# Nine diagonal states instead of eight, state 1 the first of them, and gate tiles two ahead for longer

## The edit

Nine states take their input from PE instead of eight, and the set is another one: 1, 5, 7, 8, 10, 11, 13, 14, 15. The rows of B that PE picks are those of states 0, 2, 3, 4, and three rows instead of four come by DMA. ACT copies the transposed `dx` (`dxT`) one state earlier, before the decays of state 1, and the waits follow. In the expert stages gate tiles run two ahead of the up tiles until tile 5 instead of tile 3 (`CLOSE`), so the order becomes g4 u2 g5 u3 g6 u4 u5 g7 u6 instead of g4 u2 u3 g5 u4 g6 u5 g7 u6; and DVE runs `inner_low` of tile 1 after `inner_step` of tile 2 instead of before it.

```diff
--- before.py
+++ after.py
@@ -34,13 +34,13 @@
 
 NST = 8
 NDA = 8
-DIAG = (3, 5, 7, 9, 10, 12, 13, 15)
-PICK = (0, 1, 2, 4)
+DIAG = (1, 5, 7, 8, 10, 11, 13, 14, 15)
+PICK = (0, 2, 3, 4)
 BY_ROW = [n for n in range(NS) if n not in DIAG and n not in PICK]
 B_ORDER = list(PICK) + BY_ROW + list(DIAG)
 ND_SLOTS = 4
 AHEAD = 5
-DIAG_AT = (-1, 1, 3, 5, 6, 8, 9, 11)
+DIAG_AT = (-1, 1, 3, 4, 6, 7, 9, 10, 11)
 UP_AT = (13, 15)
 C_ROWS = [(0, 1), (1, 3), (4, 4), (8, 4), (12, 4)]
 LATE = 2
@@ -54,7 +54,7 @@
 ND = NPOST + 1
 PAIRS = NPOST // 2
 LAG = 2
-CLOSE = 3
+CLOSE = 5
 WT_AT = ("up", 0)
 WEIGHTS_AT = 2
 NG = 3
@@ -487,9 +487,9 @@
                 decay(n)
                 if n == 0:
                     diagonal(DIAG[0])
-                if n == 1:
                     act.wait_ge(s["m_dxt"], 1)
                     nc.scalar.copy(dxT.rearrange("p c i -> p (c i)"), bank(4)).then_inc(s["m_dxT"], 1)
+                if n == 1:
                     nc.scalar.copy(bank(6), dx[:].rearrange("p a t -> p (a t)")).then_inc(s["m_dxp"], 1)
                 if n in DIAG_AT:
                     diagonal(DIAG[DIAG_AT.index(n)])
@@ -675,9 +675,9 @@
                 return two(bank(2 + n % 4))
 
             def times_b(n):
-                if n < 2:
+                if n in PICK[0:2]:
                     dve.wait_ge(s["m_brow"], 2)
-                    row = two(bank(5))[:, n:n + 1]
+                    row = two(bank(5))[:, PICK.index(n):PICK.index(n) + 1]
                     inputs = dx[:]
                 elif n in PICK:
                     dve.wait_ge(s["m_brow2"], 2)
@@ -692,6 +692,9 @@
                 if n == 2:
 
                     dve.wait_ge(s["m_dxT"], 1)
+                if n == 3:
+
+                    dve.wait_ge(s["m_dbx"], 2)
                 if n >= 4:
                     dve.wait_ge(s["m_scan"], n - 3)
                 row = row.broadcast_to([P, IT, T])
@@ -706,6 +709,9 @@
                     dve.wait_ge(s["m_dbx"], n + 1 - sum(d < n for d in DIAG))
                 if n >= NST:
                     dve.wait_ge(s["m_sum"], n - NST + 1)
+                if n == NS - 1:
+
+                    dve.wait_ge(s["m_scan"], n - 2)
 
             def scan(n):
                 scan_ready(n)
@@ -835,10 +841,10 @@
                     norm_low(2 * q, c)
                 route(q)
                 for j in range(NP):
-                    if j in (1, 2, NPOST):
+                    if j in (1, NPOST):
                         inner_low(q, j - 1)
                     inner_step(q, j)
-                    if j > 2 and j != NPOST:
+                    if j > 1 and j != NPOST:
                         inner_low(q, j - 1)
                 inner_low(q, NP - 1)
                 combine(q)
@@ -959,10 +965,7 @@
                 i = DIAG.index(n)
                 pe.wait_ge(s["m_dxT"], 1)
                 pe.wait_ge(s["m_diag"], i + 1)
-                if n < 4:
-
-                    pe.wait_ge(s["m_dbx"], 2)
-                else:
+                if n >= 4:
                     pe.wait_ge(s["m_scan"], n - 3)
                 for it in range(IT):
                     for c in range(NC):
```

## The computation

```python
def mamba(x, norm_scale, in_w, in_b, conv_w, conv_b, xproj_w, dt_w, dt_b, A_log, D, out_w, out_b):
    xn = x * jax.lax.rsqrt(jnp.mean(x * x, axis=-1, keepdims=True) + EPS) * norm_scale
    hidden, gate = jnp.split(xn @ in_w + in_b, 2, axis=-1)          # I = 256 channels each
    xp = jnp.pad(hidden, ((0, 0), (Kk - 1, 0), (0, 0)))
    conv = silu(sum((conv_w[k] * xp[:, k:k + Tlen, :] for k in range(Kk))) + conv_b)
    xpj = conv @ xproj_w
    ts, Bm, Cm = xpj[..., :64], xpj[..., 64:80], xpj[..., 80:]      # 16 states
    delta = softplus(ts @ dt_w + dt_b)
    A = -jnp.exp(A_log)
    def step(state, inp):
        h_t, d_t, g_t, B_t, C_t = inp
        dA = jnp.exp(A[None, :, :] * d_t[:, :, None])
        new = dA * state + d_t[:, :, None] * B_t[:, None, :] * h_t[:, :, None]
        y = jnp.einsum('bin,bn->bi', new, C_t) + D * h_t
        return (new, y * g_t)
    ...
    return ssm @ out_w + out_b

def moe(hidden_states, router_w, w_gate, w_up, w_down):             # 8 experts, top 2, 352 inner
    ...
    for e in range(NUM_EXPERTS):
        w_e = jnp.sum(weights * (top_idx == e), axis=-1)
        inter = (x @ w_up[e]) * jax.nn.silu(x @ w_gate[e])
        out = out + w_e[:, None] * (inter @ w_down[e])

x = x + mamba(layernorm(x), ...)        # x is 8 x 256 x 128, one batch element per core
x = x + moe(layernorm(x), ...)
x = x + gated_attention(layernorm(x), ...)
x = x + moe(layernorm(x), ...)
```

## The kernel as it stood

| | |
|---|---|
| median of 3 runs | 114.78 us (114.46 to 116.27) |
| the profiled execution's own time | 114.53 us |
| its span on the slowest core | 112.7 us (cores 111.5 to 112.7) |
| PE / PEld busy | 104.5 (93%) / 96.1 (85%) |
| DVE / ACT / POOL busy | 86.5 (77%) / 67.2 (60%) / 58.2 (52%) |
| chain by engine | PE 58%, DVE 14%, DMA 8%, issue 7%, ACT 6%, POOL 5% |
| granted TensorE clock | 1.0 on all cores but one (0.999) |

### Its profile

One profiled execution on the slowest core, in us unless ns is written; L12 is line 12 of the kernel. 1 busy time (PEld: TensorE's weight loads), 2 busy tenths in 40 slices (PEclk: granted clock), 3 DMA queues, 4 the chain that ended last, 5 costly groups with the idle time before them and its releaser, 6 DMA issues.

```text
span 112.7 us, 2115 instructions; the slowest of 8 cores (111.5 to 112.7 us)
## 1 busy us (share of the span) xinstructions
PE 104.5 (93%) x738; PEld 96.1 (85%) x738; DVE 86.5 (77%) x188; ACT 67.2 (60%) x154; POOL 58.2 (52%) x63
## 2 busy tenths in 40 slices
PE   3999889599999999999999999989999999999991
PEld 3977668478899988799989999869979999999981
DVE  3716379999999994746798899884583679889981
ACT  4425897999999948166677740029215848765000
POOL 7209960588889995999998960031030000292000
PEclk9999999999999999999999999999999999999999
DMA  2598009785899930000199600000000018970001
GB/s 72 136 260 264 3 18 141 249 266 210 232 309 296 329 139 6 0 0 1 53 145 199 262 0 0 0 6 3 0 0 0 6 35 204 113 302 0 6 0 47
DMA packets 4794, 12.15 MB, mean 108 GB/s; under 512 B 830, under 2 KB 2607, under 8 KB 4400
## 3 DMA queue, kind: packets, MB, share of 16 engines
q1 hardware_dynamic: 4496, 11.92, 38.7%
q10 hardware_dynamic: 288, 0.09, 0.3%
HBM read 11.83 MB, written 0.18 MB: 107 GB/s over the span
## 4 chain that ended last, share of the span: by engine, by line
PE 58%; DVE 14%; DMA 8%; issue 7%; ACT 6%; POOL 5%; SPq 0%; DVEq 0%; POOLq 0%
PE ps L983 11%; PE ps L1030 7%; PE ps L1031 6%; DMA c_rows<-bc 6%; PE ps L1035 6%; PE ps L893 5%; PE ps L969 5%; ACT inner_parts L533 4%; DVE ps L790 4%; DVE share L809 4%; DVE inner_parts L794 3%; POOL st L357 2%; PE ps L1155 2%; PE ps L1021 2%; PE ps L915 2%
## 5 line engine op out<-in xcount | busy, mean ns | idle before, releaser
L357 POOL TENSOR_TENSOR st<-st,c_rows 128x512 f32<-128x512 f32 (+1 forms) x17 | 19.0, 1145 | 7.0 <-DVE st L713 7.0
L794 DVE TENSOR_TENSOR inner_parts<-ps,inner_parts 128x512 fp32r<-128x512 f32 x22 | 15.1, 688 | 3.9 <-ACT inner_parts L533 3.6
L713 DVE TENSOR_TENSOR_SCAN st<-dA_space,ps 128x512 f32<-128x512 f32 x15 | 17.4, 1203 | 0.1
L533 ACT CAST inner_parts<-ps 128x512 fp32r<-128x512 f32 x22 | 12.9, 588 | 6.4 <-DVE ps L790 6.4
L516 ACT ACTIVATE sg<-ps 128x512 f32<-128x512 f32 x22 | 13.0, 598 | 5.5 <-PE ps L1035 5.5
L983 PE MATMUL ps<-st,ident 128*128 128x256 f32 x64 | 15.9, 384 | 0.2
L377 POOL TENSOR_TENSOR sg<-sg,wt_rem 128x512 f32<-128x512 f32 x6 | 7.8, 1295 | 15.7 <-ACT sg L516 15.2
L790 DVE TENSOR_TENSOR ps<-sg,ps 128x512 f32<-128x512 f32 x22 | 14.8, 690 | 1.1 <-PE ps L1035 1.1
L465 ACT ACTIVATE dA_space<-delta,A 128x255 f32<-128x255 f32 x32 | 13.7, 493 | 0.6 <-DVE delta L665 0.6
L983 PEld LDWEIGHTS ps<-st,ident 128*128 128x128 f32 x64 | 11.3, 190 | 2.2 <-POOL st L357 1.1
L886 PE MATMUL ps<-inner_parts,down_hi 128*128 128x256 f32 x44 | 12.2, 276 | 0.0
(11 more groups left out here) (193 smaller groups left out, 254.6 us busy)
## 6 DMA issues: line engine op xcount, KB each, us to landing
wt_all<-wt SPq DMA_DIRECT2D x2, 1024.0 KB, 8.8
c_rows<-bc SPq DMA_DIRECT2D x3, 512.0 KB, 12.0
up_raw<-up_w SPq DMA_DIRECT2D x2, 704.0 KB, 15.9
down<-down_w SPq DMA_DIRECT2D x1, 1408.0 KB, 20.0
wt_rem<-wt SPq DMA_DIRECT2D x4, 288.0 KB, 4.8
gate_raw<-gate_w SPq DMA_DIRECT2D x2, 352.0 KB, 5.6
gate_raw<-gate_w SPq DMA_DIRECT2D x1, 704.0 KB, 7.5
b_rows<-bc SPq DMA_DIRECT2D x1, 512.0 KB, 10.3
```

The lines of the kernel that those rows point to most:

```text
L357: nc.gpsimd.tensor_tensor(state, state, row, ALU.mult).then_inc(s["m_mulp"], 1)
L533: nc.scalar.copy(inner_parts[:, 0, j], two(u_bank(j))).then_inc(s["f_ih"], 1)
L713: nc.vector.tensor_tensor_scan(out=out, data0=dA[:, n % NDA].rearrange(flat), data1=bank(2 + n % 4), initial=0.0, op0=ALU.mult, op1=ALU.ad ...
L794: nc.vector.tensor_tensor(inner_parts[:, 1, j], two(u_bank(j)), inner_parts[:, 0, j].bitcast(F32), ALU.subtract).then_inc(s["f_il"], 1)
```

## On the chip

Run time went up by 1.0%.

The changed kernel takes 115.62 us (median of 4 runs, 115.36 to 116.28), the kernel before in the same comparison 114.66 us: ratio 1.0104, 95% interval 1.008 to 1.0128. That is 0.9 to 1.5 us slower by the interval. Executions in which one die shows a lower granted clock and a longer span, or which lie over 1.5% above the fastest of the same kernel, are left out of every ratio, so that a ratio need not be the quotient of two medians (1.0084 here). The profiled execution took 115.36 us with a span of 113.5 us, 0.83 us and 0.8 us over those of before.

A forecast was written before the change was run, and what follows sets the result against it. The prediction took PE to set the pace in the state stage. It summed 114.78 + 0.6 (state stage) - 0.1 (expert stages) to about 115.3 us, and expected 115.2 us in a range of 114.2 to 116.0 us.

The forecast's parts named there:

- the state stage: State stage: PE sets the pace, one more input costs 0.89 us, partly filled; 0.55 to 0.7 us longer.
- DVE's product off the path: End of state stage: DVE loses a product of 0.67 us but isn't last, PE adds until 43.84 us.
- The gap that the new input was to fill: Adds of states 3 and 4 on PE: input of state 8 fills 0.19 us, perhaps another tenth.
- state 1 as first diagonal state: Start of state stage: only swaps which input is formed first; its scan may start some 0.3 us earlier.
- POOL delivers states 2 and 3 as before: State stage: scans after state 1's get their products back between them, so POOL's delivery is unchanged.
- The expert stages: Two expert stages: gate tiles 5, 6 move ahead of up tiles 3, 4; each stage gains 0 to 0.15 us.
- Low part 2: Expert stages, DVE: up tile 5 waits for it; it comes out at the same time as before.
- product 3: Expert stages, DVE: comes 0.7 us later because its up tile does.
- The other way round that the prediction named: Both expert stages: DVE sets their end, its idle 0.65 us is really saved; 1.3 us off, about 114.1 us.

## Afterwards

### Why the prediction was right about the direction and too low on the state stage

**The main cause of the loss is the ninth diagonal input on PE**, the matmuls that form the input of a state there instead of on DVE. From 25.5 us of the span to the end of the state stage PE works without a break, and an input is 0.89 us of that on the chain of waits. The time from the start of `dx` to the first output product grew from 25.29 to 26.20 us on the undisturbed cores. A ninth diagonal state alone, added to the kernel before, made it 26.19 us and the kernel 1.0084 times as long. Four idle matmuls of the same 0.89 us, with no diagonal state added, made it 26.18 us and the kernel 1.0086 times as long. PE's time alone suffices for the loss in the state stage.

**DVE's product off the path: right.** The prediction said that the 0.67 us product that DVE loses is worth nothing, since PE adds until after DVE is done. After the change DVE's last scan waits for its input (0.54 us on core 2), DVE is done there at the same time as before, and its wait for PE's adds grew from 0.83 to 1.68 us.

**The gap that the new input was to fill: wrong.** The prediction took 0.19 us off the 0.89 us, perhaps 0.3 us, because PE waited for POOL within the adds of states 3 and 4 and the input of state 8 would lie in that gap; it put the stage at 0.55 to 0.7 us longer, and 0.91 us was measured. Two things were mis-sized. First, state 1 as first diagonal state is not neutral: with eight diagonal states it costs 0.11 us (25.40 against 25.29 us). The prediction said that POOL delivers states 2 and 3 as before; POOL starts on state 3 at 8.06 instead of 7.95 us from the start of `dx`, and PE's wait in that pair of adds grows by 0.12 us. Second, a wait for POOL that is filled comes back one state later. Timeline of PE on core 1, before and then after:

```profile
26.60 2.09 PE L983 MATMUL ps<-st,ident 128*128 128x256 f32 x8
28.53 1.05 PE L969 MATMUL ps<-diag,sp_u 128*128 128x128 f32 x8
29.42 1.03 PE L983 MATMUL ps<-st,ident 128*128 128x256 f32 x4
30.29 1.05 PE L969 MATMUL ps<-diag,sp_u 128*128 128x128 f32 x8
```

```profile
26.54 1.03 PE L986 MATMUL ps<-st,ident 128*128 128x256 f32 x4
27.41 1.05 PE L972 MATMUL ps<-diag,sp_u 128*128 128x128 f32 x8
28.30 2.11 PE L986 MATMUL ps<-st,ident 128*128 128x256 f32 x8
30.25 1.05 PE L972 MATMUL ps<-diag,sp_u 128*128 128x128 f32 x8
```

The add of state 3 now takes 1.03 us and the input of state 8 follows, but the adds of states 4 and 5 take 2.11 us where undelayed pairs take 1.89 us: the 0.2 us of waiting has moved, not gone. The last line of each shows the same: PE comes to the input of state 10 at 13.23 us from the start of `dx` before (30.29 less 17.06) and at 13.25 us after (30.25 less 17.00), and by then it has formed four diagonal inputs in both kernels, that of state 9 before and that of state 8 after being the fourth. The input in the gap was a moved one; the extra one comes later, where PE never waits, and costs its whole 0.89 us. Against eight diagonal states with state 1 first, the ninth input costs 0.80 us (26.20 against 25.40 us), so some 0.1 us was indeed filled, and state 1 took it away again: 0.80 + 0.11 = 0.91 us. Only on core 2, where a late row of C had put POOL behind the scans, was the gap of 0.19 us filled for good, and there the late row cost more than that.

**The expert stages: right in size.** The prediction gave each 0 to 0.15 us for gate tiles formed ahead for longer and the low part of tile 1 taken after product 2. Each is 0.05 us shorter on most cores, and with the changed order alone the kernel took 0.9992 times as long (0.9973 to 1.0012). DVE's idle 0.65 us ahead of the low part of tile 1 became waits of 0.52, 0.15 and 0.15 us for the up tiles. Low part 2 comes out at the same time, as forecast (5.21 us behind product 0 instead of 5.25 us on core 2); product 3, which was to come 0.7 us later, comes only 0.1 us later (4.60 instead of about 4.5 us). The other way round that the prediction named, both idle times saved in full for 1.3 us, did not come true for that reason: DVE waits for PE in that stretch.

**The sum.** 0.91 us in the state stage less 0.10 us in the expert stages is 0.81 us, and the profiled executions differ by 0.83 us (114.53 and 115.36 us). The medians differ by 0.96 us. In the profiled execution after, two cores waited 0.5 and 1.3 us for a row of C, and the stage of the second was 26.38 us; before, no core did. In two other kernels with nine diagonal states waits of 1.0 us for such a row left the stage at 26.2 us, and one of 1.37 us made it 26.45 us. Whether such late rows make up the rest of the ratio of 1.0104 was not shown.

**What undoing the ninth state alone gives back** could be misread. The changed kernel with eight diagonal states still took 1.0092 times as long as the kernel before, although five of its eight cores had state stages 0.8 us shorter. On the other three the rows of B landed about 12 us after their issue, and DVE waited for them. With the first of these rows sent ahead of four rows of C the ratio fell to 1.0012 (0.9996 to 1.0027) with all stages at 25.4 us. So the ninth input costs its time wherever the rows come in time. That nine states make late rows of B rarer, as three rows are spread instead of four, was not tested; nor does the slack that DVE has at the end of the stage help here, as PE waits for POOL in the adds of states 4 and 5 right behind.

PE's price per input and add is that of f32 operands: an add of a state is two matmuls of 128x256 in 0.87 us on the chain, 0.43 us each, while the expert stages' fp32r products of the same shape stand there with 0.12 us each. The Trainium skill, page "FP8 and Floating Point Precision", section "TensorE Precision Notes", says that true FP32 takes four passes through the PE array; the ratio of 3.6 here is near that.

### What to carry to other kernels

Before work is moved from one engine to another, look at which of the two is done last in that stage; here the giver (DVE) ended 1.6 us ahead of the taker (PE), so the saved 0.67 us was worth nothing and the added 0.89 us counted in full. But ask it for the place of the work and not for the engine: DVE was off the path at the end of the stage and on it at the scan of state 5, where a wait of 0.85 us for late rows of B lengthened the stage by 0.87 us. The product saved lay behind that point, since both kernels make the inputs of states 0, 4, 6 and two of states 1 to 3 on DVE; what one saved ahead of it is worth was not tested. Don't subtract a short wait as filled until the producer's pace is followed two items further: if the producer sets the spacing, the wait reappears behind the filled slot. Count, too, whether the item in the slot is an extra one or one moved there. When an experiment that undoes the cause doesn't bring the time back, look at each core: the slowest one may be held by something else.

### What was not expected of the hardware

- Landing times of the same transfer differ between neighbouring cores. In the kernel before the four rows of B landed after 10.6, 10.3, 10.2 and 9.2 us on cores 0, 2, 5 and 6, and after 8.2, 8.2, 8.4 and 7.4 us on their neighbours 1, 3, 4 and 7: one core of each two is late. It is not always so: with the changed expert stages alone they landed after 10.0 and 10.4 us on cores 0 and 1. The Trainium skill, page "HBM Reference", section "Specifications (TRN2)", says that the two cores of a pair share the bandwidth of their memory domain. No run here shows whether that is the cause; none took one core of a pair away.
- With state 1 as first diagonal state and eight of them, the rows landed after 11.1 to 13.2 us on 7 of the 24 cores of three profiled executions, against at most 10.6 us in the kernel before, though the transfers are the same. The cause is open.
- In the same kernels the attention stage (from the sum of the first expert stage to the first gate matmul of the second) took 12.27 us on most cores instead of 12.10 us; with nine diagonal states it was 12.09 to 12.12 us. In them DVE's products of `sg` with `qvec` wait 0.43 us for ACT, which they don't in the kernel before. No instruction of that stage was changed; this is open too.
